# The border products of a test-time-training scan: all 128 rows, one step earlier, with clearing and gram transfers placed elsewhere

**Profiler page.** One profiled execution on the slowest core, in us unless ns is written; L12 is line 12 of the kernel. 1 busy time (PEld: TensorE's weight loads), 2 busy tenths in 40 slices (PEclk: granted clock), 3 DMA queues, 4 the chain that ended last, 5 costly groups with the idle time before them and its releaser, 6 DMA issues. The chain is left out here.

```text
span 5174.4 us, 94435 instructions
## 1 busy us (share of the span) xinstructions
PE 3921.4 (76%) x28446; PEld 2377.1 (46%) x28447; DVE 3297.7 (64%) x9273; ACT 2440.4 (47%) x7205; POOL 1882.2 (36%) x1787
## 2 busy tenths in 40 slices
PE   5999994343233224998499999999997779999966
PEld 2444442333233223777255455555554235555543
DVE  4777776888787684886322233333444479999966
ACT  2555554555454452776011144442111567777755
POOL 4555540111111111443377000003563137777751
PEclk9999996555555565999699999999998789999977
DMA  3555554444554434674433233333554533333334
GB/s 110 190 185 194 190 184 113 90 90 97 97 107 85 84 77 127 198 219 149 139 127 126 72 90 91 91 91 100 142 143 142 149 105 113 117 114 115 119 107 135
DMA packets 677605, 648.81 MB, mean 125 GB/s; under 512 B 135048, under 2 KB 627928, under 8 KB 675288
## 3 DMA queue, kind: packets, MB, share of 16 engines
q1 hardware_dynamic: 640472, 569.84, 38.5%
q0 software_dynamic: 36864, 75.55, 5.4%
HBM read 346.55 MB, written 286.06 MB: 122 GB/s over the span
## 5 line engine op out<-in xcount | busy, mean ns | idle before, releaser
L826 PE MATMUL p_bank<-ttt_hist,p_mkc 4*16 4x64 f32 (+14 forms) x11520 | 364.1, 291 | 725.1 <-DMA ttt_hist<-p_gout 711.0
L826 PEld LDWEIGHTS p_bank<-ttt_hist,p_mkc 4*16 4x16 f32 (+14 forms) x11520 | 356.6, 126 | 732.7 <-DMA ttt_hist<-p_gout 664.7
L1662 POOL DMA_INDIRECT ttt_hist<-s_ys,moe_idx x256 | 245.7, 960 | 854.3 <-DMA s_ys<-ttt_hist 698.3
L759 POOL TENSOR_TENSOR p_rstd<-p_varb,p_half 128x3 f32<-128x3 f32 x128 | 155.7, 1217 | 986.7 <-ACT p_varb L772 986.7
L1721 DVE TENSOR_TENSOR p_hid<-p_sil,p_bank 128x512 f32<-128x512 f32 x192 | 132.1, 688 | 588.8 <-PE p_bank L1818 556.3
L1673 ACT ACTIVATE p_sil<-p_bank 128x512 f32<-128x512 f32 x192 | 114.6, 597 | 743.6 <-PE p_bank L1809 743.6
L2498 DVE SCALAR_TENSOR_TENSOR p_u<-p_pad,p_cw,p_u 128x512 f32<-128x512 f32 x480 | 372.0, 796 | 14.9 <-ACT p_u L2395 11.3
L1784 DVE COPY ttt_hist<-p_bank 128x384 f32<-128x384 f32 x136 | 75.9, 558 | 383.2 <-PE p_bank L1835 383.2
L1818 PEld LDWEIGHTS p_bank<-p_wdn,p_hid 128*128 128x128 f32 x1536 | 244.4, 189 | 142.5 <-issue 120.5
L1818 PE MATMUL p_bank<-p_wdn,p_hid 128*128 128x192 f32 x1536 | 299.9, 339 | 0.0
L2572 PE MATMUL p_bank<-p_xt,layer_wi 128*128 128x512 f32 x512 | 254.6, 621 | 57.8 <-ACT p_u L2395 37.3
(11 more groups left out here) (429 smaller groups left out, 11041.8 us busy)
## 6 DMA issues: line engine op xcount, KB each, us to landing
p_row<-s_da SPq DMA_DIRECT2D x128, 384.0 KB, 3.6
p_h<-s_h SPq DMA_DIRECT2D x96, 384.0 KB, 3.8
s_h<-p_h SPq DMA_DIRECT2D x96, 384.0 KB, 2.9
s_xs<-p_zeros SPq DMA_DIRECT2D x16, 1632.0 KB, 13.4
ttt_hist<-s_xs SPq DMA_DIRECT2D x136, 192.0 KB, 2.4
s_ys<-ttt_hist SPq DMA_DIRECT2D x136, 192.0 KB, 2.0
s_zc<-p_zc SPq DMA_DIRECT2D x128, 192.0 KB, 1.9
s_qz<-p_qz SPq DMA_DIRECT2D x128, 192.0 KB, 2.0
```

Source lines behind the costliest of these rows:

```text
L826: last = nc.tensor.matmul(bk[o + kk // 2][32 * r:32 * r + C, col:col + HD], mkc[0:k, q, b, h * C:(h + 1) * C], hist[0:k, q * CB + b, h * H ...
L1662: nc.gpsimd.indirect_dma_start(out=found[i % 2][:, (2 * x + k) * GB + j, :], out_offset=None, in_=s.ys, in_offset=at(k, b)).then_inc(fetch ...
```

**Starting point.**

| | before |
|---|---|
| median of 3 runs | 5175.47 us (5166.78 to 5178.88) |
| profiled execution, time | 5176.46 us |
| profiled execution, span | 5174.4 us |
| border products (L826), PE busy over the scan | 364.1 us |
| VectorE's first step of the first chunk (L866) | at 823.85 us |
| border reads at L870: first, last of 15 | at 889.82 us, 1906.60 us |
| last chunk's queue ends with a store of a gradient | at 1957.45 us |

**Task.**

```python
def step(carry, ins):
    W, bb = carry
    q, k, v, e = ins
    Z = jnp.einsum('bhd,bhde->bhe', k, W) + bb[:, :, 0, :]
    g = _ln_l2_grad(Z, v - k, ttt_g, ttt_b)
    e4 = e[:, :, None, None]
    Wn = W - e4 * (k[..., :, None] * g[..., None, :])
    bn = bb - e4 * g[:, :, None, :]
    ...
_, ys = jax.lax.scan(step, (W1_0, b1_0), xs)
```

**Patch.**

- The border products contract all 128 rows of `hist` and `mkc`; both are cleared ahead, `hist` in the stage before by GpSimd and VectorE, `mkc` at the scan's start by GpSimd.
- They start after the third gradient (`EARLY = 3`), and VectorE carries the last five (`LATE = 5`) to the next chunk.
- `mkc` has two buffers; its quarters are transferred one by one, two after the third gradient of an even chunk, one at its end, and one at the end of the odd chunk ahead.
- ScalarE evicts at the ends of steps 4, 5 and 6 and once within step 6, in place of twice in step 5 and twice in step 6. Odd quarters are evicted into the part of `zc` that was used up.
- The gradients of steps 3 to 7 are stored together at the chunk's end. The clearing is in 64 stores in place of 16.
- `s.corr` is laid out by quarter, step and batch.

```diff
-BLANKS = 16
+BLANKS = 64
 C2 = C // 2
 NC2 = T // C2
-LATE = C2 // 2
+EARLY = 3
+LATE = C2 - EARLY
...
+            nc.gpsimd.memset(keep.hist[:, 0:B // 2, :], 0.0)
...
+            nc.vector.memset(keep.hist[:, B // 2:B, :], 0.0)
...
-            def load_grams(pair):
-
-                n = C * pair + C2 - LATE
-                sp.wait_ge(caught, max(2 * pair - 1, 0) * NQ + CREDIT)
-                for q in range(NQ):
-                    sp.dma_start(mkc[0:n, q, :, :], s.mk[q * CB:(q + 1) * CB, 0:n, pair, :, :].rearrange("b s h t -> s b (h t)")).then_inc(mkc_in[q], 16)
+            def load_grams(pair, q):
+
+                n, x = C * pair + C2 - LATE, pair % 2
+                sp.wait_ge(mkc_zero, x + 1 + CREDIT)
+                sp.wait_ge(caught, max(2 * pair - 3, 0) * NQ + CREDIT)
+                sp.dma_start(mkc[0:n, x, q, :, :], s.mk[q * CB:(q + 1) * CB, 0:n, pair, :, :].rearrange("b s h t -> s b (h t)")).then_inc(mkc_in[x][q], 16)
...
                 for j in range(C2):
-                    keep_gradient(c * C2 + j)
+                    if j < EARLY:
+                        keep_gradient(c * C2 + j)
                     if more and j == 0:
                         load_chunk(c + 1)
+                    if j == EARLY:
+                        if c % 2 == 0 and pair < NC:
+                            load_grams(pair, 1)
+                            load_grams(pair, 2)
+                        for x in range(3 if c % 2 else 1):
+                            blank(filled)
+                            filled += 1
                     if more and j == 4:
                         spread(c + 1, 0)
+                        collect(c + 1, 0)
                     if more and j == 5:
                         spread(c + 1, 1)
+                        collect(c + 1, 1)
+                    if more and j == 6:
                         spread(c + 1, 2)
-                    if more and j == 6:
+                        collect(c + 1, 2)
                         spread(c + 1, 3)
-                        if c % 2 == 0:
-                            load_grams(c // 2 + 1) if c + 2 < NC2 else None
-                    if j == (6 if c % 2 else 0):
-                        blank(c)
+                        collect(c + 1, 3)
+                    if j == C2 - 1:
+                        for late in range(EARLY, C2):
+                            keep_gradient(c * C2 + late)
+                        if c % 2 == 0 and pair < NC:
+                            load_grams(pair, 3)
+                        if c % 2 and pair + 1 < NC:
+                            load_grams(pair + 1, 0)
+                        for x in range(2):
+                            blank(filled)
+                            filled += 1
...
+            for x in range(2):
+                nc.gpsimd.memset(mkc[:, x, :, :, :], 0.0).then_inc(mkc_zero, 1)
...
-                if c + 1 < NC2 and j in (5, 6):
-                    evict(c + 1, 2 * (j - 5))
+                if c + 1 < NC2 and j == 6:
+                    evict(c + 1, 2)
                 act.wait_ge(beta_ready, t + 1 + CREDIT)
...
-                if c + 1 < NC2 and j in (5, 6):
-                    evict(c + 1, 2 * (j - 5) + 1)
+                if c + 1 < NC2 and j in (4, 5):
+                    evict(c + 1, j - 4)
                 if c + 1 < NC2 and j == 6:
+                    evict(c + 1, 3)
...
-                k = c * C2 - LATE
-                pe.wait_ge(hist_in[0], 16 * LATE * c + CREDIT)
+                pair = c // 2
+                pe.wait_ge(hist_in[0], 16 * EARLY * c + CREDIT)
...
-                                                    mkc[0:k, q, b, h * C:(h + 1) * C], hist[0:k, q * CB + b, h * HD:(h + 1) * HD],
+                                                        mkc[:, pair % 2, q, b, h * C:(h + 1) * C], hist[:, q * CB + b, h * HD:(h + 1) * HD],
```

More of the change, by code:

```diff
@@ L635, in ttt_scan @@
         mkb = sb("mkb", [B, 2, C2, H, C])
-        mkc = sb("mkc", [T, B // CB, CB, H * C])
+        mkc = sb("mkc", [T, 2, B // CB, CB, H * C])
         mkn = sb("mkn", [B, LATE, H, C])
         corr = sb("corr", [B, C2, D])
-        cev = sb("cev", [128, 2, CB // 4, D])
-        zeros = sb("zeros", [T // 2, D])
+        cev = sb("cev", [128, CB // 4, D])
+        zeros = sb("zeros", [T // 4, D])
         gout = sb("gout", [B, C2, D])
@@ L654, in ttt_scan @@
         zc_in = [sem(f"zc_in_{p}") for p in range(2)]
-        mkc_in = [sem(f"mkc_in_{p}") for p in range(B // CB)]
+        mkc_in = [[sem(f"mkc_in_{x}_{q}") for q in range(B // CB)] for x in range(2)]
+        mkc_zero = sem("mkc_zero")
         caught, evacuated = sem("caught"), sem("evacuated")
@@ L674, in cols, with evicted @@
             return slice(c % 2 * C2, c % 2 * C2 + C2)
+        def evicted(c, q):
+            return zc[:, (c - 1) % 2, 0:C2 // 2, :, :].rearrange("p t k d -> p (t k) d") if q % 2 else cev[:, :, :]
         def loads_of(c):
@@ L684, in weights @@
             return mkb[:, 1 - c % 2, C2 - 1, :, cols(c)] if c % 2 else mkn[:, LATE - 1, :, cols(c)]
+        moved = s.corr.rearrange("b t d -> (b t d)")[0:B * C2 * D].rearrange("(q t x d) -> q t x d", q=NQ, t=C2, d=D)
         @block.sync
@@ L711, in spread, with collect @@
                 for r in range(4):
-                    sp.dma_start(s.corr[q * CB + r:(q + 1) * CB:4, 0:C2, :].rearrange("b t d -> t b d"),
-                                 cev[32 * r + c % 2 * C2:32 * r + c % 2 * C2 + C2, x, :, :]).then_inc(corr_out[x], 16)
+                    sp.dma_start(moved[q, :, r * (CB // 4):(r + 1) * (CB // 4), :], evicted(c, q)[32 * r + c % 2 * C2:32 * r + c % 2 * C2 + C2, :, :]).then_inc(corr_out[x], 16)
+            def collect(c, q):
+                n, x = (c - 1) * NQ + q, q % 2
@@ L714, in spread @@
                 sp.wait_ge(corr_out[x], 64 * (n // 2 + 1) + CREDIT)
-                sp.dma_start(corr[q * CB:(q + 1) * CB, :, :], s.corr[q * CB:(q + 1) * CB, 0:C2, :]).then_inc(corr_in, 16)
+                sp.dma_start(corr[q * CB:(q + 1) * CB, :, :], moved[q, :, :, :].rearrange("t b d -> b t d")).then_inc(corr_in, 16)
             def keep_gradient(t):
                 sp.wait_ge(g_ready, t + 1 + CREDIT)
-                sp.dma_start(hist[t:t + 1, :, :], gout[:, t % C2, :]).then_inc(hist_in[t % C2 // LATE], 16)
+                sp.dma_start(hist[t:t + 1, :, :], gout[:, t % C2, :]).then_inc(hist_in[0 if t % C2 < EARLY else 1], 16)
@@ L722, in blank @@
             def blank(k):
                 n = NT * TS // BLANKS
-                sp.dma_start(s.xs[k * n:(k + 1) * n, :].rearrange("(x p) d -> p x d", p=T // 2),
-                             zeros[:, :].unsqueeze(1).to_broadcast([T // 2, n // (T // 2), D])).then_inc(blanked, 16)
+                sp.dma_start(s.xs[k * n:(k + 1) * n, :].rearrange("(x p) d -> p x d", p=T // 4),
+                             zeros[:, :].unsqueeze(1).to_broadcast([T // 4, n // (T // 4), D])).then_inc(blanked, 16)
@@ L728, in _ @@
             load_chunk(0)
-            load_grams(0)
+            for q in range(NQ):
+                load_grams(0, q)
+            load_grams(1, 0)
             sp.wait_ge(zeros_set, 1 + CREDIT)
+            filled = 0
             for c in range(NC2):
                 more = c + 1 < NC2
+                pair = c // 2 + 1
                 for j in range(C2):
-                    keep_gradient(c * C2 + j)
+                    if j < EARLY:
+                        keep_gradient(c * C2 + j)
                     if more and j == 0:
@@ new lines, in _ @@
+                    if j == C2 - 1:
[8 more added lines that the diff above has]
+                            filled += 1
+            assert filled == BLANKS
@@ L748, in _ @@
             for x in range(2):
-                sp.wait_ge(hist_in[x], 16 * T // 2 + CREDIT)
+                sp.wait_ge(hist_in[x], 16 * NC2 * (LATE if x else EARLY) + CREDIT)
             sp.wait_ge(blanked, 16 * BLANKS + CREDIT)
@@ L802, in evict @@
                 for y in range(4):
-                    last = nc.scalar.activation(cev[:, x, 2 * y:2 * y + 2, :], bk[o + y][:, 0:2 * D].rearrange("p (k d) -> p k d", k=2), ACT.Copy)
+                    last = nc.scalar.activation(evicted(c, q)[:, 2 * y:2 * y + 2, :], bk[o + y][:, 0:2 * D].rearrange("p (k d) -> p k d", k=2), ACT.Copy)
                 last.then_inc(evacuated, 1)
@@ L818, in _ @@
                     n, o = (c - 1) * NQ + q, q % 2 * 4
-                    pe.wait_ge(mkc_in[q], 16 * (c // 2 + 1) + CREDIT)
+                    pe.wait_ge(mkc_in[pair % 2][q], 16 * (pair // 2 + 1) + CREDIT)
                     if n >= 2:
                         pe.wait_ge(evacuated, n - 1 + CREDIT)
[L822 to L826, removed]
-                                                    mkc[0:k, q, b, h * C:(h + 1) * C], hist[0:k, q * CB + b, h * HD:(h + 1) * HD],
-                                                    start=True, stop=True)
+                    for kk in range(CB // 4):
+                        for r in range(4):
```

(10 more changed lines are left out.)

**After the run.** New time over old: 1.0306, so slower.

| | before | after |
|---|---|---|
| median beside each other | 5171.12 us | 5335.94 us (5318.83 to 5337.13) |
| ratio, 95% interval | | 1.0306 (1.0286 to 1.0325) |
| profiled span | 5174.4 us | 5333.4 us |
| first step of the scan | at 823.85 us | at 821.98 us |
| border reads, first and last of 15 | 889.82, 1906.60 us | 885.22, 2066.14 us |

A forecast was written before the change was run, and what follows sets the result against it. The border loop was taken to set the chunk; 14 x 66 + 5 = 929 against 1016.8 gives -88, first border -3, clearing +6, end stores +6: about -79 us, 5097 us, 8 in 10 between 5070 and 5135.

The forecast's parts named there:

- the price of the gram transfers: Gram transfers, quartered and issued after the gradients that the products need, should cost at most some 5 us in all.
- The strongest way to be slower: Two gram quarters sent at step 3 hold back spreads some 16 us per even chunk: about 5195 us; slower, chance 0.06.
- An ordinary chunk of 66 us: A chunk of the scan without outlying delays, 68.17 us before, was put at 66 us.
- VectorE's side: One more carried gradient costs VectorE 3.5 us a chunk, making its own path 61 us before eviction costs.
- Contracting 128 rows costs nothing: Border products over all 128 rows should cost nothing, the granted clock having been no lower with more rows.
- The terms at the ends: Costs outside the 14 chunks: GpSimd's clearing before its first step, +6 us, and late stores at the end, +6 us.
- the clearing ahead of the first step: GpSimd's clearing ahead of its first step, an estimate, adds 6 us.
- The late stores at the end: Five late gradients and two clearing stores at the end add 6 us.
- The first border: The first border was to come sooner, taking 3 us off the total.
- the earlier start: Starting border products after the third gradient brings them forward by one step, about 6 us.

**Why the prediction was wrong.**

The prediction was 5097 us, between 5070 and 5135, with 0.88 on faster; measured were 5335.94, beside 5171.12 of the kernel before: 3.06% slower.

**The main cause.** Keeping five gradients for VectorE in place of four took one row off each transfer of grams, and left 19, 35, 51, 67, 83, 99 and 115 rows. A transfer of 67 or 83 rows is worked off by a single DMA engine, and everything behind it in the one queue waits: the next chunk's inputs and the spreads of the corrections. While such transfers ran, 16 to 17 GB/s were moved, against 65 to 67 with transfers of 68 and 116 rows, whose largest divisor up to 16 is 4. In the chunk with 67 rows the DMA engines moved 16 GB/s, at a DMA share of 0.08, for 25 us in which every engine of the core stood, and that chunk and the one with 83 rows took 130 and 149 us in place of about 68. With the same rows sent in two transfers, a multiple of 16 and the last 3, and nothing else altered, the changed kernel took 5091.59 us, 244 us less. With one row taken off the transfers of the kernel before, and nothing of the change in it, that kernel went from 5174.8 to 5374.76 us.

**The step that failed** was the price of the gram transfers: "Quartered and issued after those gradients, they should cost at most some 5 us in all." Between the first border and the last they cost 235.8 us more than with the transfers cut: 1180.9 us as changed against 945.1. The prediction gave no working for the 5 us. It took the transfers' place in the queue for the trouble, and a new place for the cure. The profile of before already said otherwise: its two outlying chunks, 81.2 and 97.7 us, follow the transfers of 68 and 116 rows (largest divisor 4), while those of 84 and 100 rows (14 and 10) left 68.4 and 73.0 us. It was how they were split: cutting them where they stood, in the kernel before, took those two chunks to 70 us and the kernel to 0.9898 of its time. Even with the cut, the 5 us were too low: the six chunks of the changed kernel in which three quarters are sent took 69.5 us on the average and the seven odd ones 66.2, some 20 us in all.

**The strongest way to be slower** was named by the right symptom, gram quarters at step 3 holding back the spreads, but with the wrong size and cause: 16 us in each even chunk, giving 5195 us. It was about 60 and 80 us in the two chunks in which the quarters of 67 and 83 rows were sent, 20 to 30 us in the chunk after each, and at most some 13 us elsewhere, and bytes did not decide it: 99 rows went by in a chunk of 67.5 us. With the clearing put back to its old stores and places the two chunks stayed at 141 and 158 us, so it was not the clearing behind them either.

**An ordinary chunk of 66 us**: near in number, but not by the mechanism. With the transfers cut in both kernels, the 14 chunks average 67.5 us in the changed one (945.1 / 14) and 69.5 in that of before (972.8 / 14): 2.0 less, where 3.3 was forecast. The prediction said that starting after the third gradient brings the products forward by about 6 us. It did not. The third gradient was ready 22.3 us after the border read, 6 us sooner than the fourth had been, but the products began at 33.8 us, against 34.2 in the kernel before, both with cut transfers. The store of that gradient, which they need, took 11 us from issue to landing in place of 6. The gram quarter and the clearing stores now sent at a chunk's end delay the next chunk's inputs, 1536 KB, to shortly ahead of it. Only in the last of the 14 chunks, with no quarter sent ahead of it, did the products begin 28.7 us in, near the 27.4 that the prediction implies. What each of these transfers does to that store, no run takes apart.

VectorE's side came as said. Its work rose from 56.6 to 59.7 us, 3.1 where 3.5 was forecast. Its waits for ScalarE in the scan fell from 118.0 us to 11.0, again with cut transfers in both; the wait at the border stayed near 4 us a chunk.

**Contracting 128 rows costs nothing**: it cost nothing, but its effect was not nothing. The products took PE 289.8 us in place of 364.1, because the granted clock rose within them, and from first to last 21.9 us in place of 25.4 in each chunk with cut transfers. The border waited for them: in 10 of the 14 chunks the last quarter's eviction began within 0.05 us of their end, ScalarE having waited for it. From the two averages the faster products are worth up to some 3.5 us a chunk, an estimate, which is more than the 2.0 us by which a chunk became shorter. No run holds the clock down, so that share is argued and not shown.

**The terms at the ends**: the clearing ahead of the first step was put at +6 us. GpSimd's clearing of `mkc` took 10.37 us, from 812.5, and the first step began at 821.98 us, not later than before. The late stores at the end, put at +6, cost nothing: from the last border to the first load of the next stage there were 63.5 us before (1906.60 to 1970.14) and 62.0 after (2066.14 to 2128.14). The first border was put 3 us sooner and came 4.6 sooner.

So the sum without the price of the gram transfers was near the 5091.59 us of the cut kernel, and that is in good part luck. The 14 chunks took 945.1 us where 929 were forecast, 16 more; the two terms at the ends that did not come, 12 us, and a first border at 880.74 us, 6 us sooner than forecast, made up for it; and within the chunks faster products, put at nothing, stood in for the earlier start.

**What to carry to other kernels.**

When a change moves a loop bound or an overlap by one, look at every DMA whose outermost size follows from it, and factor that size: a prime number of rows can cost more than the whole change brings. Cut such a transfer into a multiple of 16 rows and a short rest. In a profile, the sign here was a long issue of something small with a DMA share of 0.08 while engines stood, and the transfer at fault was issued before it; a chunk that is long by itself among equals is worth explaining before a price is taken from its neighbours. And when a start is moved forward, see in the trace of after that it moved: here the data were ready 6 us sooner, and their store took 5 us longer.

**What the runs showed of the hardware that was not expected.**

- One DMA engine moved the 192-byte pieces of these transfers at 16 to 17 GB/s. In the kernel before with one row fewer, four quarters of 67 rows held the queue from 1327.74 us until the inputs were issued at 1429.52, 101.8 us for 4 x 67 x 32 = 8576 pieces: 11.9 ns a piece. Two gradient stores are within that time. Four of 83 rows took 125.6 us (1554.26 to 1679.82) for 10624 pieces, 11.8 ns a piece. With the transfers cut, whole chunks ran at 97 to 102 GB/s.
- A transfer at the head of the queue stops the issuing engine, not only the transfers: the issue of 408 KB of zeros behind one quarter of 83 rows and five gradients took 43.5 us, the median of such issues being 1.6 us.
- The 768 products of one border, contracted over 28 rows, ran at a granted clock of 0.50 (1.2 GHz) and took PE 25.90 us; those of the same border contracted over 128 rows, most of them zeros, were granted 0.94 on the average and took 18.88 us. The granted clock was 0.58 over the first 3.5 us of that run, after 45.19 us without a product, and 1.00 (2.4 GHz) from 1062 us on. Windows of the two, of after and then of before:

```profile
1058.53:1082.00 23.47, 18.88 (x768) 18.11 (x768) 21.76 (x60) 13.06 (x53) 3.17 (x2) 0.94 0.29 64
```

```profile
1061.68:1088.00 26.32, 25.90 (x768) 25.41 (x768) 19.19 (x52) 12.07 (x50) 1.70 (x2) 0.50 0.24 49
```
